# Loading the stacks of queries and keys by one transfer for each run of part blocks

## The edit

The stacks of queries and keys of a buffer become the two halves of one tensor, so each partition holds 8 KB of queries and then 8 KB of keys. One transfer loads a run of n blocks for both halves: its source reads, for each of the 8n partitions, one row of 8 KB in the query blocks and one row at a fixed distance, in block 6 - n and on. An instance then has three loads of 128, 256 and 384 KB in place of six of 64, 64, 128, 128, 192 and 192 KB. The counts that the store and TensorE wait for go from 96 to 48.

```diff
-        qs = [sb(f"qs{i}", [128, H, T], BF16) for i in range(3)]
-        ks = [sb(f"ks{i}", [128, H, T], BF16) for i in range(3)]
+        qks = [sb(f"qks{i}", [128, 2, H, T], BF16) for i in range(3)]
+        qs = [both_of[:, 0] for both_of in qks]
+        ks = [both_of[:, 1] for both_of in qks]
...
                 alone(sp, passed["sp"])
-                wait(sp, stacked[r], 96 * turn3(kind, k, off))
+                wait(sp, stacked[r], 48 * turn3(kind, k, off))
                 sp.dma_start(scratch[r].rearrange("c d h n -> (d h) c n"), parts[r][:, :, :]).then_inc(parts_out[r], 16)
...
                 for c, n in RUNS:
-                    for dst, first in ((qs, 0), (ks, 6 - n)):
-                        sp.dma_start(dst[r][KD * c:KD * (c + n), :, :],
-                                     scratch[r, first:first + n].rearrange("c d h n -> (c d) h n")).then_inc(stacked[r], 16)
+                    start = scratch[r]
+                    two = bass.AP(start.tensor, start.offset, [[H * T, KD * n], [(6 - n) * KD * H * T, 2], [1, H * T]])
+                    sp.dma_start(qks[r][KD * c:KD * (c + n), :, :, :].rearrange("p j h n -> p j (h n)"),
+                                 two).then_inc(stacked[r], 16)
...
                 if h == 0:
-                    pe.wait_ge(stacked[r], 96 * (turn3(kind, k, off) + 1))
+                    pe.wait_ge(stacked[r], 48 * (turn3(kind, k, off) + 1))
```

## The program it belongs to

```python
def attention(x, Wq, Wk, Wv):                     # instance A
    q, k, v = (split into 16 heads of 8) of x @ Wq.T, x @ Wk.T, x @ Wv.T
    attn = softmax(einsum('bqhd,bkhd->bhqk', q, k) / sqrt(128))
    return einsum('bhqk,bkhd->bqhd', attn, v)
def ffn(x, ...):
    n1 = ln(x)
    p = softmax(mean(n1) @ mha_rw + mha_rb)
    q, k, v = projections of n1, for m in (0, 1)   # instances B0, B1
    ctx = softmax(q k^T / sqrt(8)) v
    x = x + sum_m p[m] * (ctx[m] @ wo[m] + bo[m])
    n2 = ln(x)
    choose 2 of 8 experts for each batch; h = gelu(n2 @ fw1[e]); return x + sum p[e] * (h @ fw2[e])
x = x + layernorm(attention(layernorm(x), ...))
x = x + layernorm(ffn(layernorm(x), ...))
```

## Where the time went without the edit

| what | value |
|---|---|
| time, median of 3 runs | 944.82 us (942.15 to 946.71) |
| the profiled execution: its own time, its span | 943.48 us, 941.5 us |
| TensorE busy | 854.9 us (91%) |
| VectorE busy | 721.6 us (77%) |
| ScalarE busy | 633.5 us (67%) |
| GpSimd busy | 263.9 us (28%) |
| DMA: packets, bytes, share of 16 engines | 56,482 packets, 64.52 MB, 36.2% |
| mean granted clock of TensorE | 0.986 |

### Profiler output for the unedited kernel

The page is one execution under the profiler, slowest core; times in us unless marked ns, Lnnn a source line. Parts: engine busy times, 40 slices in busy tenths (PEclk is TensorE's granted clock), DMA queues, the critical chain, the costliest instruction groups (busy, mean ns, idle before and its releaser), DMA issues.

```text
span 941.5 us, 25099 instructions
## 1 busy us (share of the span) xinstructions
PE 854.9 (91%) x7652; PEld 506.5 (54%) x7652; DVE 721.6 (77%) x1865; ACT 633.5 (67%) x1384; POOL 263.9 (28%) x412
## 2 busy tenths in 40 slices
PE   3687599999999999999999999999999997878995
PEld 2343255555555556555556555555555553534885
DVE  7684688878888878888887878787978785753666
ACT  2167277777778777777777777777777765647652
POOL 5102423232324232323233333323222122100233
PEclk9999799999999999999999999999999999989999
DMA  5423543534253433434343342534344223220011
GB/s 151 89 36 110 110 76 74 81 69 83 53 90 62 86 66 78 75 68 83 69 73 79 68 85 51 92 58 77 63 83 73 53 53 68 51 36 3 12 39 40
DMA packets 56533, 65.17 MB, mean 69 GB/s; under 512 B 5723, under 2 KB 50396, under 8 KB 51868
## 3 DMA queue, kind: packets, MB, share of 16 engines
q1 hardware_dynamic: 56482, 64.52, 36.2%
HBM read 42.69 MB, written 20.97 MB: 68 GB/s over the span
## 4 chain that ended last, share of the span: by engine, by line
PE 67%; DMA 14%; DVE 6%; issue 6%; ACT 3%; POOL 2%; DVEq 1%; SPq 1%; POOLq 0%; ACTq 0%
PE e_ps L729 18%; PE o_ps L747 18%; PE s_ps L719 15%; DMA qs<-shiftrow 10%; PE miscX L645 3%; PE miscY L670 3%; DMA ks<-part_scratch 3%; PE miscX L710 2%; DVE rowmax L1060 2%; PE miscY L657 2%; PE miscY L676 2%; PE miscX L701 1%; ACT probs L846 1%; DMA part_scratch<-parts 1%; PE o_ps L803 1%
## 5 line engine op out<-in xcount | busy, mean ns | idle before, releaser
L1060 DVE TENSOR_REDUCE rowmax<-s_ps 128x2 f32<-128x512 f32 x768 | 515.0, 685 | 155.9 <-PE s_ps L719 149.9
L846 ACT ACTIVATE probs<-e_ps 128x512 f32<-128x512 f32 x768 | 445.2, 597 | 193.6 <-PE e_ps L729 188.5
L719 PE MATMUL s_ps<-ks,qs 126*128 126x256 bf16 x1536 | 301.2, 278 | 31.8 <-DMA ks<-part_scratch 23.8
L729 PE MATMUL e_ps<-qs,ks 128*128 128x256 bf16 x1536 | 298.6, 276 | 15.2 <-DMA qs<-shiftrow 10.6
L747 PE MATMUL o_ps<-probs,vext 128*32 128x256 f32 x3072 | 246.1, 392 | 0.1
L729 PEld LDWEIGHTS e_ps<-qs,ks 128*128 128x128 bf16 x1536 | 118.4, 98 | 156.6 <-ACT probs L846 83.3
L719 PEld LDWEIGHTS s_ps<-ks,qs 126*128 126x128 bf16 x1536 | 148.7, 99 | 65.3 <-DVE rowmax L1060 20.8
L747 PEld LDWEIGHTS o_ps<-probs,vext 128*32 128x32 f32 x3072 | 60.6, 108 | 82.1 <-issue 77.1
L355 POOL TENSOR_TENSOR rest<-qk,parts 128x512 f32<-128x512 f32 x46 | 54.0, 1175 | 135.7 <-ACT parts L879 135.7
L363 POOL TENSOR_TENSOR parts<-rest,parts 128x512 bf16<-128x512 f32 x46 | 53.3, 1159 | 3.7
L531 POOL TENSOR_SCALAR var_epsa<-mva 128x2 f32<-128x2 f32 x16 | 3.5, 220 | 152.2 <-DVE mva L1111 152.2
(11 more groups left out here) (127 smaller groups left out, 860.3 us busy)
## 6 DMA issues: line engine op xcount, KB each, us to landing
part_scratch<-parts SPq DMA_DIRECT2D x48, 384.0 KB, 2.6
qs<-part_scratch SPq DMA_DIRECT2D x48, 192.0 KB
ks<-part_scratch SPq DMA_DIRECT2D x48, 192.0 KB
qs<-part_scratch SPq DMA_DIRECT2D x48, 128.0 KB
ks<-part_scratch SPq DMA_DIRECT2D x48, 128.0 KB
qs<-part_scratch SPq DMA_DIRECT2D x48, 64.0 KB
ks<-part_scratch SPq DMA_DIRECT2D x48, 64.0 KB
out<-result SPq DMA_DIRECT2D x16, 128.0 KB, 1.8
```

Source lines behind the costliest of these rows:

```text
L719: last = pe.matmul(s_ps[h % 2][:, q * T:(q + 1) * T], qs[r][0:SHIFT, h, q * 128:(q + 1) * 128], ks[r][0:SHIFT, h, :], start=True, stop=True)
L729: last = pe.matmul(e_ps[h % 2][:, q * T:(q + 1) * T], ks[r][:, h, q * 128:(q + 1) * 128], qs[r][:, h, :], start=True, stop=True)
L846: act.activation(probs[:, h, :], e_ps[h % 2][:, :], ACT.Exp).then_inc(e_done, 1)
L1060: dve.tensor_reduce(rowmax[:, h // HALF, :, h % HALF:h % HALF + 1], s_ps[h % 2][:, :].rearrange("p (q n) -> p q n", q=QT), AX_X, ALU.max). ...
```

## Measured

Slower: a run takes 1.1% more time than it did.

The kernel with joined loads took 955.94 us (median of 4 runs, 953.18 to 956.42) against 944.81 us before; the ratio is 1.0114, 95% interval 1.0083 to 1.0145. Its profiled execution took 953.18 us with a span of 951.2 us, 9.7 us more than the span before.

What follows compares the result with a forecast made beforehand. TensorE, busy 91% of the span, was taken to hide most loads. Exposed loads gave 4.8 us and shift rows perhaps 1 us: 6 us at most of 944.8, taken as 5, so 939.8 us, 8 in 10 between 934.5 and 945.5.

Steps and rivals of the forecast that it cites:

- A load that hides behind TensorE's work: Loads of the stacks that TensorE's work covers, TensorE being busy for 91% of the span: the change is worth nothing there.
- the four exposed loads: Four places where the first scores wait for a stack's last load, 23.8 us in all; each to shorten by 1.2 us.
- Three issues less, and a more even tail: At each exposed load: issues save about 1.1 us, evener tail 0.5 us; partly hidden, so 1.2 us, four giving 4.8 us.
- Transfers of 16, 32 and 48 rows: In the load's tail: might share the 16 DMA engines more evenly, worth another 1 us a load, counted at half.
- Shorter loads: Shift rows queued behind the loads: shorter loads give back perhaps 1 us of their 10.6 us of waits.
- The strongest way to the other side: Joined transfers read two distant blocks per partition and might use fewer DMA engines: about 955 us; slower had chance 0.11.
- the first half: Of the strongest way to the other side: rows spread over fewer DMA engines, each exposed load 2 us longer.
- Its second half: Of the strongest way to the other side: shift rows wait longer behind the load; no separate size given.

## Looking back

### Why the prediction was wrong

The prediction said 939.8 us, within 934.5 to 945.5 us; the kernel took 955.9 us, against 944.8 us before. The main cause is this: with one transfer for both stacks (queries and keys), the load of an instance drains 0.21 us later (8.15 us after its first issue in place of 7.94 us). A small transfer that TensorE waits for in most instances, the second row of shifts, is issued in the middle of the load and lands only behind its last rows, so it lands later too (5.55 us after its issue in place of 5.32 us), once an instance in the steady stretch. When the load was issued behind that row, the loss was gone: 930.49 us with three joined transfers and 929.89 us with six, where the kernel before took 943.91 us on the same chip.

- **A load that hides behind TensorE's work was put at nothing.** This step failed, and it is the one that turned the sign. The load itself was hidden, as it landed 8 us ahead of its use, but it was not harmless: what it did to another transfer was exposed. The wait of the shifted scores for the row of shifts stood in the table of waits with 10.6 us in 15 places and as 10% of the chain that ended last. I put these rows behind the four exposed loads and took them for something that could only give time back, but they stand behind the hidden loads, once an instance. The wait grew to 18.5 us in 24 places and 16% of the chain.
- **The table of waits, from which the rows of shifts were costed, understated them.** It showed 15 places, but in 27 of the 38 steady instances of the kernel before, the first shifted matmul of head 8 starts within 0.1 us of that row's landing (median 47 ns). In those instances a further delay of the row is a delay of TensorE, whether the table shows idle time there or not.
- **Three issues less, and a more even tail, were to make each of four exposed loads 1.2 us shorter, 4.8 us in all.** This failed too: the four waits went from 23.8 us to 24.6 us. An exposed load got no shorter: 8.98 us before and 8.99 us after, from the first issue to TensorE's start at the load that ends near 100 us. The issues ended 1.2 us sooner, and the last landing came 8.24 us after the last issue in place of 7.02 us. The first rows start 0.9 us after the first issue in both kernels, and in the steady stretch the rows from the 17th to the 56th start only 0.03 to 0.07 us sooner with three issues, so the later issues were nearly hidden in the load. The Trainium skill's rule, in the page DMA: Bandwidth & Descriptors, section "Issuing engines are not separate DMA queues", is that issue time is usually small beside the transfer itself. The trace agrees: an issue took 0.28 to 0.42 us here, and the load 8.98 us.
- **Transfers of 16, 32 and 48 rows were to share the DMA engines more evenly than those of 8, 16 and 24 (0.5 us a load).** They do not. The counts of 4-byte packets fit 8, 16 and 12 DMA engines for 8, 16 and 24 partitions, with one row a partition or with two. The same page of the Trainium skill, in the section "Why a DMA increments its semaphore by 16 and not by 1", says that the number of DMA engines is the largest one up to 16 that divides the slowest dimension on both sides, and that for transfers issued from SyncE or ScalarE they are the lowest-numbered ones. The packet counts agree with the numbers 8, 16 and 12, and no run here shows which engines they are. If they start at the same engine each time, eight DMA engines carry 8 of the 96 rows each, four carry 6 and four carry 2, before as after. The windows in the load near 100 us fit such a tail in both kernels, as shares of all 16 engines: from 1.19 to 0.54 before, and from 0.91 to 0.49 and later 0.31 after.
- **Shorter loads were to give back 1 us of the waits for rows of shifts.** The link was right and the sign wrong, since the load got longer: these waits grew by 7.9 us.
- **The strongest way to the other side** was put at 955 us, by rows on fewer DMA engines and exposed loads 2 us longer each. Its time came out by luck, since the first half, which carried 8 us of it, did not happen: the number of DMA engines did not change, and the four exposed waits grew by 0.8 us in all. Its second half, rows of shifts that wait longer behind the load, is what happened, and it needed only 0.23 us each.

What the runs shown here exclude, each with its ratio to the kernel before: the new addresses of the stacks (six transfers into neighbouring stacks took 944.73 us, ratio 1.0000), the order within SyncE's queue (with six transfers and the row on ScalarE's queue, the row still landed after 5.31 us and the ratio was 1.0005), and the big joined transfer (the run of three blocks joined alone took 942.59 us, ratio 0.9988). The run of one block joined alone took 958.15 us, ratio 1.0137, with a load of 8.17 us: it is enough for the whole loss. Its 16 rows of 8 KB go to 8 partitions in pairs, and the first eight rows of such a load take 0.60 to 0.65 us each, where the first eight of a load by six transfers take 0.44 us. Why this makes the load end later stays open. With that run alone joined, the rows from the 17th to the 56th start 0.08 to 0.20 us earlier than before and those in the last quarter 0.17 to 0.27 us later, but nothing that I ran takes these apart.

### What to carry to other kernels

Before costing a change to a large hidden transfer, look which small transfers are issued while it drains and whether an engine starts right at their landing; the delay of each such landing is multiplied by their count. Do not count issue time as saved before the trace shows that rows would start sooner for it: here three issues less gave nothing. When a small, urgent transfer is issued while a large one that has slack drains, try to issue the large one behind it: here this gave 1.5% with a few lines, while a second queue gave nothing.

### What was not expected of the hardware

- A transfer of 8 KB that lands 1.9 us after its issue with no load ahead of it took 5.3 us while a load of 768 KB drained, from its own queue (5.31 us) as from the load's queue (5.32 us).
- Two transfers of 8 rows of 8 KB, joined to one of 16 rows for the same 8 partitions, made a load of 96 rows 0.23 us longer; the same joining for 24 partitions did not (7.90 us in place of 7.94 us).
